# Edge counts of a graph layer: one Vector operation makes a batch's four target one-hots, into one of two sets of buffers chosen by the batch number's parity

## The chip, the cores and the metric

The program runs on one core of a Trainium2 chip. The metric is the device time of one execution in microseconds (us). TensorE is called PE in the profile, VectorE DVE, ScalarE ACT, GpSimd POOL and SyncE SP; PEld is TensorE's weight load.

## What is computed

The reference adds the outputs of several layers on 1250 nodes of 1024 features. The change lies in the first graph layer, whose core is this, with 40000 edges sorted by `dst`:

```python
h = x @ W
al = h @ a_l
ar = h @ a_r
e = jnp.exp(-jax.nn.leaky_relu(al[src] + ar[dst], negative_slope=0.1))
rowsum = jax.ops.segment_sum(e, src, num_segments=N)
h_prime = jax.ops.segment_sum(e[:, None] * h[dst], src, num_segments=N)
h_prime = h_prime / (rowsum[:, None] + EPS)
```

The weight of an edge depends on its source and target alone. So the kernel counts how many edges run from each source node to each target node, a 1250 x 1250 matrix of counts, multiplies it by the weights, and does both sums as matrix products.

## The kernel before

The kernel is a row of phases with a barrier between them. The change touches `phase_edges0`, which counts the edges. The 1250 nodes are `NT` = 10 tiles of `P` = 125 targets (outer loop over `d`). The edges are 80 batches of 500, and a batch is `SUB` = 4 parts of 125 edges, one edge in each partition. A table in memory gives for each tile the first batch that has a target in it (`lo`), how many batches there are (`cnt`), and the batches done in the tiles before (`base`). A batch whose targets lie in two tiles is done in both.

For each part `q` the Vector engine makes two one-hot matrices in float16. Both compare a row of node numbers (`iota16`) with one number in each partition, that of the edge's node, held as float32 in `dst_f` and `src_f`:

- `ohd[:, q, :]`, 125 wide: which target of the tile is the edge's (L695)
- `ohs[:, q, :]`, 1250 wide: which node is the edge's source (L697)

The tensor engine then adds the transposed target one-hot times the source one-hot to the counts: three matmuls of 500, 500 and 250 columns into three PSUM banks, with `ohd[:, q, :]` as the weights (L740). A tile's counts are opened and closed by matmuls with zero weights (L734, L744).

Two semaphores order the work. `s_oh` counts parts whose one-hots are made; PE waits for it before a part. `s_used` counts parts that PE has finished, and starts at 4; before part number `u` the Vector engine waits until it has reached `u + 1`, that is, until PE has finished part `u - 4`, which used the same buffers. So there are four pairs of buffers, one for each `q`, used again by every batch.

After the one-hots of tile `d` the Vector engine runs `weighted(d - 1)`: it takes the smaller of two exponentials that ScalarE made (L682) and multiplies the three banks of counts by it (L685). In that time it makes no one-hots.

A wait in this program language is put on the next instruction of the engine. `hold(eng)` is an increment of a semaphore that nobody reads (L235): a wait ahead of it is then taken by an instruction of its own, and not by the one after it, whose address comes from registers.

`falls`, `stage2` and `stage3` are scratch memory: the second half of `stage2` holds one of the exponentials.

Of the kernel before, what the change touches and what calls it, by code (L numbers as in the profile page):

```python
# [16 lines left out]
F16 = mybir.dt.float16  # L17
# [3 lines left out]
ALU = mybir.AluOpType  # L21
ACT = mybir.ActivationFunctionType
AX = mybir.AxisListType
ds = bass.ds

N = 1250
P = 125
# [7 lines left out]
SUB = 4  # L35
# [48 lines left out]
def build(nc, A, out, stop=99):  # L84

    with ExitStack() as ctx:
        def sb(name, shape, dt=F32):
            return ctx.enter_context(nc.sbuf_tensor(name, shape, dt))
# [3 lines left out]
        def sem(name):  # L92

            phase_sems.append(nc.alloc_semaphore(name=name))
            return phase_sems[-1]
# [24 lines left out]
        featA, bigB, bigC, ring, stage1, stage2, stage3, stage4, more = [sb(name, shape) for name, shape in shapes]  # L120
# [12 lines left out]
        iota16 = sb("iota16", [P, N], F16)  # L133
        src_i = sb("src_i", [P, NB * SUB], I32)
        src_f, dst_f = more[0:P, 0:NB * SUB], more[0:P, NB * SUB:2 * NB * SUB]
# [97 lines left out]
        def hold(eng):  # L233

            eng.sem_inc(idle, 1)  # L235
# [401 lines left out]
        def batches(eng, d):  # L637

            return [eng.value_load(table[0:1, i, ds(d, 1)], min_val=0, max_val=(NB - 1, NB, NB * NT)[i])
                    for i in range(3)]  # L640

        def batch(lo, r, past=0):

            return nc.s_assert_within(lo + r, 0, NB - 1 + past, skip_runtime_bounds_check_because="the table keeps "
                                      "first <= NB - 1 and first + count <= NB")

        def phase_edges0():

            s_dg, s_al, s_alb, s_ez, s_c, s_free, s_oh, s_used, s_own = (sem("e0_" + x) for x in (
                "diag", "al", "alb", "expz", "count", "free", "onehot", "used", "own"))
            al, ar = small[0:P, 128:128 + NT], small[0:P, 144:144 + NT]
            minus_ar = [small[0:P, 160 + 16 * i:160 + 16 * i + NT] for i in range(2)]
            ohs = stage1[0:P, :].bitcast(F16)[:, 0:SUB * N].rearrange("p (q n) -> p q n", q=SUB)
            ohd = stage2[0:P, :].bitcast(F16)[:, 0:SUB * P].rearrange("p (q n) -> p q n", q=SUB)
            alb = stage3[0:P, 0:N]
            zero16 = gatT[0:P, 0, 0:P // 2 + 1].bitcast(F16)[:, 0:P]
            diag = gatT[0:P, 1, 0:N].rearrange("p (t n) -> p t n", t=NT)  # L660
            falls = [(stage2[0:P, 256:256 + N], stage3[0:P, N:2 * N]),
                     (more[0:P, 2 * NB * SUB:2 * NB * SUB + N], stage4[0:P, N:2 * N])]
            emat = bigC[0:P, 0:NT * N].rearrange("p (t n) -> p t n", t=NT)
            counts = lambda d: [bank[3 * (d % 2) + ch][0:P, 0:w] for ch, (a, w) in enumerate(FCH)]
            with nc.Block() as block:  # L665
                @block.vector
                def _(dve):
                    st = Steps(dve, s_own)
                    nc.vector.memset(zero16, 0.0)
                    nc.vector.tensor_tensor(diag, ident[0:P, 0:P].rearrange("p (o n) -> p o n", o=1)  # L670
                                            .to_broadcast([P, NT, P]),
                                            al.rearrange("p (t o) -> p t o", o=1).to_broadcast([P, NT, P]),
                                            ALU.mult).then_inc(s_dg, 1)
                    for i, slope in enumerate((1.0, 0.1)):
                        last = nc.vector.tensor_scalar(minus_ar[i], ar, -slope, None, ALU.mult)
                    last.then_inc(s_dg, 1)

                    def weighted(d):

                        e1, e2 = falls[d % 2]  # L680
                        dve.wait_ge(s_ez, d + 1)
                        st.link(nc.vector.tensor_tensor(e1, e1, e2, ALU.min))  # L682
                        dve.wait_ge(s_c, d + 1)
                        for (a, w), count in zip(FCH, counts(d)):
                            m = nc.vector.tensor_tensor(emat[:, d, a:a + w], count, e1[:, a:a + w], ALU.mult)  # L685
                        m.then_inc(s_free, 1)

                    for d in range(NT):
                        lo, cnt, base = batches(dve, d)
                        with dve.Fori(0, cnt) as r:  # L690
                            for q in range(SUB):
                                u = (base + r) * SUB + q
                                j = batch(lo, r) * SUB + q
                                dve.wait_ge(s_used, u + 1)
                                nc.vector.tensor_scalar(ohd[:, q, :], iota16[:, d * P:(d + 1) * P], dst_f[:, ds(j, 1)],  # L695
                                                        None, ALU.is_equal)
                                nc.vector.tensor_scalar(ohs[:, q, :], iota16[:], src_f[:, ds(j, 1)], None,  # L697
                                                        ALU.is_equal).then_inc(s_oh, 1)
                        if d:
                            weighted(d - 1)  # L700
                    weighted(NT - 1)

                @block.scalar
                def _(act):

                    act.wait_ge(s_al, 1)
                    for ch, (a, w) in enumerate(FCH):
                        nc.scalar.copy(alb[:, a:a + w], bank[5 + ch][0:P, 0:w]).then_inc(s_alb, 1)
                    act.wait_ge(s_dg, 2)
                    act.wait_ge(s_alb, 3)  # L710
                    for d in range(NT):
                        if d >= 2:
                            act.wait_ge(s_free, d - 1)
                        for i, slope in enumerate((1.0, 0.1)):
                            last = nc.scalar.activation(falls[d % 2][i], alb, ACT.Exp, bias=minus_ar[i][:, d:d + 1],
                                                        scale=-slope)
                        last.then_inc(s_ez, 1)

                @block.tensor
                def _(pe):  # L720
                    pe.wait_ge(s_dg, 1)
                    for t in range(NT):
                        m = nc.tensor.matmul(bank[5 + t // 4][0:P, (t % 4) * P:(t % 4 + 1) * P], ones[0:P, 0:P],
                                             diag[:, t, :], start=True, stop=True)
                    m.then_inc(s_al, 1)
                    pe.sem_inc(s_used, SUB)
                    for d in range(NT):
                        lo, cnt, base = batches(pe, d)
                        if d == 1:
                            pe.wait_ge(s_alb, 3)  # L730
                        if d >= 2:
                            pe.wait_ge(s_free, d - 1)
                        for (a, w), count in zip(FCH, counts(d)):
                            nc.tensor.matmul(count, zero16, iota16[:, a:a + w], start=True, stop=False,  # L734
                                             skip_group_check=True)
                        with pe.Fori(0, cnt) as r:
                            for q in range(SUB):
                                pe.wait_ge(s_oh, (base + r) * SUB + q + 1)
                                for (a, w), count in zip(FCH, counts(d)):
                                    m = nc.tensor.matmul(count, ohd[:, q, :], ohs[:, q, a:a + w],  # L740
                                                         start=False, stop=False, skip_group_check=True)
                                m.then_inc(s_used, 1)
                        for (a, w), count in zip(FCH, counts(d)):
                            m = nc.tensor.matmul(count, zero16, iota16[:, a:a + w], start=False,  # L744
                                                 stop=True, skip_group_check=True)
                        m.then_inc(s_c, 1)
# [1865 lines left out]
        if stop >= 3:  # L2612
            phase_edges0()
# [68 lines left out]
```

## Time and profile before

| | |
|---|---|
| median of 3 runs | 3712.2 us (3708.32 to 3713.29) |
| the profiled execution | 3712.91 us |
| its span, first to last instruction | 3711.2 us |
| mean granted TensorE clock | 0.885 |
| PE busy | 2926.9 us, 79% |
| DVE busy | 1849.2 us, 50% |
| the counting loop | 233 to 489 us of the span |

A row of a timeline gives the start and the length of a group of instructions in us, the engine, the line, the operation, what it writes and reads, how many there are, and in brackets how long the engine stood idle before it and what ended that. Rows named DVEq, ACTq or PEldq are instructions of an engine's sequencer, such as register arithmetic. "issue" stands where the trace shows nothing that was waited for.

### The profile page before, as it was taken

Reading aid. Unit: us, or ns where it says so; the run is one execution under the profiler, and the core shown is the slowest. Engines: PE = TensorE matmul, PEld = TensorE weight load, DVE = VectorE, ACT = ScalarE, POOL = GpSimd, SP = SyncE. Lnnn points to the kernel's source line nnn. Section 1 sums busy time; section 2 is a strip of 40 time slices with the busy share of each in tenths; the row PEclk is TensorE's granted clock in tenths of the full one; section 3 lists DMA queues with packets and bytes.
Section 4 is the critical chain, followed back from the end, with each engine's and each line's share of the span. In section 5 each row is a group of like instructions: output and inputs, shape, how many; then the busy total and the mean of one; then the engine's idle time right before and its main releaser. Section 6 shows DMA issues by size and latency. Waiting matters only on the chain. (4 is left out here: it accounts for less than half of the span.)

```text
span 3711.2 us, 52243 instructions
## 1 busy us (share of the span) xinstructions
PE 2926.9 (79%) x15844; PEld 2393.8 (65%) x15845; DVE 1849.2 (50%) x3192; ACT 790.0 (21%) x1430; POOL 489.0 (13%) x470
## 2 busy tenths in 40 slices
PE   2999899699998777069994638978888888679577
PEld 2865478588987645056662537867768777659545
DVE  4079941255445434832223447766566666352433
ACT  1110111222321021011221123333333333130111
POOL 0000000000000000000112034544344343000000
PEclk9999999899998879558997669999999999889778
DMA  4000012111114101134754243333233233541001
GB/s 145 27 23 0 1 40 57 37 37 38 35 48 139 45 12 56 57 128 160 280 199 129 77 91 99 95 83 91 76 81 88 72 87 82 146 95 35 23 23 61
DMA packets 208996, 287.30 MB, mean 77 GB/s; under 512 B 45158, under 2 KB 168787, under 8 KB 207769
## 3 DMA queue, kind: packets, MB, share of 16 engines
q1 hardware_dynamic: 149430, 194.42, 17.9%
q0 software_dynamic: 54320, 71.87, 7.2%
q10 hardware_dynamic: 5040, 18.35, 1.2%
q8 instruction: 119, 1.95, 0.2%
q14 instruction: 87, 0.71, 0.1%
HBM read 218.33 MB, written 64.60 MB: 76 GB/s over the span
## 5 line engine op out<-in xcount | busy, mean ns | idle before, releaser
L2151 POOL DMA_INDIRECT bigB<-XL,edge_ix x320 | 406.1, 1269 | 146.2 <-issue 73.1
L567 PE MATMUL banks<-ident,stage 125*128 125x125 f32 x400 | 85.0, 386 | 318.9 <-DVEq L529 310.2
L2191 PE MATMUL banks<-bigB,bigC 125*128 x960 | 264.5, 422 | 49.6 <-ACT bigC L2285 47.9
L577 PE MATMUL banks<-stage_r,featA_r 128*125 128x256 f32 x960 | 271.8, 283 | 21.4 <-DVE bigB_r L1297 13.1
L567 PEld LDWEIGHTS banks<-ident,stage 125*128 125x128 f32 x400 | 68.8, 203 | 335.3 <-issue 300.6
L1690 POOL DMA_INDIRECT featA<-XN,tok_i x35 | 33.0, 944 | 1904.5 <-POOLq L1473 1659.6
L577 PE MATMUL banks<-stage_r,bigB_r 128*125 128x256 f32 x960 | 272.1, 283 | 0.0
L2191 PEld LDWEIGHTS banks<-bigB,bigC 125*128 125x128 f32 x960 | 192.2, 205 | 101.1 <-issue 66.7
L577 PE MATMUL banks<-ring_r,featA_r 128*125 128x256 f32 (+1 forms) x800 | 246.0, 307 | 0.0
L740 PE MATMUL banks<-stage 125*125 125x500 f16 (+1 forms) x1068 | 221.8, 361 | 4.7 <-DVE stage L697 4.7
L577 PEld LDWEIGHTS banks<-stage_r,featA_r 128*125 128x125 f32 x960 | 180.6, 188 | 22.7 <-issue 22.7
L697 DVE TENSOR_SCALAR stage<-iota,more 125x1250 f16<-125x1250 f16 x356 | 194.4, 546 | 0.0
L740 PEld LDWEIGHTS banks<-stage 125*125 125x125 f16 x1068 | 123.4, 139 | 102.8 <-DVE stage L697 69.0
L577 PEld LDWEIGHTS banks<-stage_r,bigB_r 128*125 128x125 f32 x960 | 180.5, 188 | 0.3 <-issue 0.3
L577 PE MATMUL banks<-ring_r,bigB_r 128*125 128x256 f32 x640 | 179.9, 281 | 0.0
L781 PE MATMUL banks<-bigB,bigC 125*125 125x256 f32 (+1 forms) x800 | 175.4, 382 | 5.0 <-PEq L665 5.0
L781 PEld LDWEIGHTS banks<-bigB,bigC 125*125 125x125 f32 x800 | 151.0, 189 | 29.3 <-issue 5.3
L577 PEld LDWEIGHTS banks<-ring_r,featA_r 128*125 128x125 f32 x800 | 151.8, 190 | 7.6
L2324 ACT ACTIVATE bigC<-bigC x119 | 35.1, 295 | 518.3 <-DVE bigC L2472 518.1
L591 PE MATMUL banks<-ring,featA 128*125 128x256 f32 x640 | 140.3, 383 | 2.0 <-ACTq L615 2.0
L2216 PE MATMUL banks<-bigB_r,featA_r 128*125 128x256 f32 x480 | 135.4, 282 | 0.0
L2178 PE MATMUL banks<-stage_r,bigC_r 125*125 x712 | 113.7, 305 | 27.3 <-DVE bigC_r L2376 20.4
(399 smaller groups left out, 6403.2 us busy)
## 6 DMA issues: line engine op xcount, KB each, us to landing
bigC<-in_L_ffn_W SPq DMA_DIRECT2D x32, 1024.0 KB, 10.5
YS<-featA ACTq DMA_DIRECT2D x35, 512.0 KB, 4.3
bigC<-DR SPq DMA_DIRECT2D x80, 125.0 KB, 3.1
XN<-stage SPq DMA_DIRECT2D x20, 448.0 KB
ring<-in_L_mix_W_qkv SPq DMA_DIRECT2D x8, 1024.0 KB, 7.9
bigB<-XL,edge_ix POOLq DMA_INDIRECT x320, 4.0
KS<-bigC SPq DMA_DIRECT2D x20, 250.0 KB
VS<-bigC SPq DMA_DIRECT2D x20, 250.0 KB
```

The source lines that it names most:

```text
L567: m = nc.tensor.transpose(bank[2 * i + k // 4][:, (k % 4) * P:(k % 4 + 1) * P], y[:, i, k * 128:(k + 1) * 128], ident[0:P, 0:P])
L577: m = nc.tensor.matmul(out_, a, b, start=(i == 0), stop=(i == len(todo) - 1))
L591: m = nc.tensor.matmul(bank[u % 4][0:P, 0:cw], lhs(k, t), w[:, k, :], start=(k == 0), stop=(k == nk - 1))
L697: nc.vector.tensor_scalar(ohs[:, q, :], iota16[:], src_f[:, ds(j, 1)], None, ALU.is_equal).then_inc(s_oh, 1)
L740: m = nc.tensor.matmul(count, ohd[:, q, :], ohs[:, q, a:a + w], start=False, stop=False, skip_group_check=True)
L781: m = nc.tensor.matmul(bank[u % 4][0:P, 0:width], emat[:, d, t * P:(t + 1) * P], tokH[:, d, first:first + width], start=(d == 0), stop=(d ...
L1690: nc.gpsimd.indirect_dma_start(out=xg[t % 4], out_offset=None, in_=XN, in_offset=bass.IndirectOffsetOnAxis(ap=tok_i[:, t:t + 1].bitcast(U3 ...
L2151: nc.gpsimd.indirect_dma_start(out=xg[:, (k * 4 + g) * XW:(k * 4 + g + 1) * XW], out_offset=None, in_=XL, in_offset=bass.IndirectOffsetOnA ...
L2178: m = nc.tensor.matmul(bank[g // 2][0:P, (g % 2) * HID:(g % 2 + 1) * HID], oht[:, g * P:(g + 1) * P], sq(x[:, ds(t, 1), :]), start=False, ...
L2191: m = nc.tensor.matmul(sq(banks[:, ds((i + 2) % 3 + 5, 1), 0:XW]), pts[:, g, :], xg[:, ds(at * 4 * XW + g * XW, XW)], start=(g == 0), stop ...
L2216: m = nc.tensor.matmul(to, *((a, b) if what == "q" else (b, a)), start=(i == 0), stop=(i == len(todo) - 1), skip_group_check=True)
L2324: nc.scalar.activation(cs[:, ds(i % 4, 1)], negm[:, ds(w, 1)], ACT.Exp, scale=-1.0, bias=mnew).then_inc(s_cs, 1)
```

## The change

The target one-hots are laid out in two sets of four (500 numbers each), and the scratch behind them moves from column 256 to column 512 of `stage2`. At `q == 0`, behind the wait that is there already and a `hold`, one `tensor_tensor` compares the tile's 125 node numbers with the four target columns of the batch, both operands spread out by broadcasts, and writes the set `(base + r) % 2`. The four `tensor_scalar` of 125 elements are gone. The four `tensor_scalar` of 1250 elements stay, each behind its wait. On PE each part's wait is now taken by a `hold`, and the weights' address comes from the register with the parity.

```diff
-            ohd = stage2[0:P, :].bitcast(F16)[:, 0:SUB * P].rearrange("p (q n) -> p q n", q=SUB)
+            ohd = stage2[0:P, :].bitcast(F16)[:, 0:2 * SUB * P].rearrange("p (i n) -> p i n", i=2)
-            falls = [(stage2[0:P, 256:256 + N], stage3[0:P, N:2 * N]),
+            falls = [(stage2[0:P, 512:512 + N], stage3[0:P, N:2 * N]),
...
                                 dve.wait_ge(s_used, u + 1)
-                                nc.vector.tensor_scalar(ohd[:, q, :], iota16[:, d * P:(d + 1) * P], dst_f[:, ds(j, 1)],
-                                                        None, ALU.is_equal)
+                                if q == 0:
+                                    hold(dve)
+                                    nc.vector.tensor_tensor(
+                                        ohd[:, ds((base + r) % 2, 1), :].rearrange("p o (q n) -> p (o q) n", q=SUB),
+                                        iota16[:, d * P:(d + 1) * P].rearrange("p (o n) -> p o n", o=1)
+                                        .to_broadcast([P, SUB, P]),
+                                        dst_f[:, ds(j, SUB)].rearrange("p (q o) -> p q o", o=1).to_broadcast([P, SUB, P]),
+                                        ALU.is_equal)
                                 nc.vector.tensor_scalar(ohs[:, q, :], iota16[:], src_f[:, ds(j, 1)], None,
                                                         ALU.is_equal).then_inc(s_oh, 1)
...
                                 pe.wait_ge(s_oh, (base + r) * SUB + q + 1)
+                                hold(pe)
+                                target = ohd[:, ds((base + r) % 2, 1), q * P:(q + 1) * P].rearrange("p o n -> p (o n)")
                                 for (a, w), count in zip(FCH, counts(d)):
-                                    m = nc.tensor.matmul(count, ohd[:, q, :], ohs[:, q, a:a + w],
+                                    m = nc.tensor.matmul(count, target, ohs[:, q, a:a + w],
                                                          start=False, stop=False, skip_group_check=True)
                                 m.then_inc(s_used, 1)
```

## Rows read from the trace of the kernel before

**Rows 1.** The page: the span, busy time by engine, and the span in 40 slices.

```profile
span 3711.2 us, 52243 instructions
...
PE 2926.9 (79%) x15844; PEld 2393.8 (65%) x15845; DVE 1849.2 (50%) x3192; ACT 790.0 (21%) x1430; POOL 489.0 (13%) x470
...
PE   2999899699998777069994638978888888679577
...
DVE  4079941255445434832223447766566666352433
```

**Rows 2.** Busy time in the counting loop: us and count of each engine, granted clock, DMA.

```profile
core 0: us, PE busy (x) PEld busy (x) DVE busy (x) ACT busy (x) POOL busy (x), PEclk, DMA share, GB/s
233.00:490.00 257.00, 237.61 (x1145) 134.13 (x1145) 246.31 (x745) 28.15 (x24) 0.00 (x0) 0.96 0.00 0
```

**Rows 3.** Groups of instructions by line, 230 to 495 us: busy us, mean ns | idle before.

```profile
L740 PE MATMUL banks<-stage 125*125 125x500 f16 x712 | 220.6, 404 | 4.7 <-DVE stage L697 4.7
L697 DVE TENSOR_SCALAR stage<-iota,more 125x1250 f16<-125x1250 f16 x356 | 194.4, 546 | 0.0
...
L695 DVE TENSOR_SCALAR stage<-iota,more 125x125 f16<-125x125 f16 x356 | 90.8, 255 | 11.0 <-issue 5.0 <-PE banks L740 4.4 <-PEq L726 1.0
```

**Rows 4.** Waits in 235 to 488 us: total us, times, longest us.

```profile
PEld banks L740 <- DVE stage L697: 68.4, 292, 0.9
...
DVE stage L695 <- PE banks L740: 4.4, 5, 2.5
```

**Rows 5.** Timeline of DVE and PE's loads in the loop, 339.8 to 345.5 us.

```profile
339.85 0.26 DVE L695 TENSOR_SCALAR stage<-iota,more 125x125 f16<-125x125 f16 x1 [0.33 <-PE banks L740]
...
340.05 4.73 PEld L740 LDWEIGHTS banks<-stage 125*125 125x125 f16 x27
340.52 0.26 DVE L695 TENSOR_SCALAR stage<-iota,more 125x125 f16<-125x125 f16 x1
340.69 0.54 DVE L697 TENSOR_SCALAR stage<-iota,more 125x1250 f16<-125x1250 f16 x1
341.15 0.25 DVE L695 TENSOR_SCALAR stage<-iota,more 125x125 f16<-125x125 f16 x1
...
344.40 0.54 DVE L697 TENSOR_SCALAR stage<-iota,more 125x1250 f16<-125x1250 f16 x1
344.85 0.25 DVE L695 TENSOR_SCALAR stage<-iota,more 125x125 f16<-125x125 f16 x1
344.99 0.40 PEld L740 LDWEIGHTS banks<-stage 125*125 125x125 f16 x3 [0.22 <-DVE stage L697]
...
345.47 0.26 DVE L695 TENSOR_SCALAR stage<-iota,more 125x125 f16<-125x125 f16 x1
```

**Rows 6.** One part on PE: its first weight load, and its last two matmuls.

```profile
341.65 0.14 PEld L740 LDWEIGHTS banks<-stage 125*125 125x125 f16 x1
...
341.97 0.48 PE L740 MATMUL banks<-stage 125*125 125x500 f16 x2
```

**Rows 7.** `tensor_tensor` with broadcast operands in the routing phase, and one in graph layer two.

```profile
1654.85 2.83 DVE L1590 TENSOR_TENSOR stage<-iota,stage 125x2560 f16<-125x2560 f16 x1
1657.59 0.95 DVE L1594 TENSOR_TENSOR stage<-iota,stage 125x350 f16<-125x350 f16 x2
...
L1594 DVE TENSOR_TENSOR stage<-iota,stage x2: 516/516/517, 1657.6 to 1658.0; 125x350 f16<-125x350 f16 x2
...
2783.44 1.29 DVE L2387 TENSOR_TENSOR bigC<-bigB,banks 125x512 f32<-125x512 f32 x2
```

**Rows 8.** Timeline in graph layer two, round instructions that stand behind a `hold`.

```profile
2773.94 0.16 DVE L2472 TENSOR_TENSOR bigC<-bigC 128x1 f32<-128x1 f32 x1 [0.27 <-DVE bigC L2468]
2774.09 0.59 ACT L2285 COPY bigC<-banks 125x512 f32<-125x512 f32 x1 [1.29 <-PE banks L2246]
...
2774.62 0.72 DVE L2402 SCALAR_TENSOR_TENSOR bigC<-bigC,banks  x2 [0.51 <-issue]
...
2775.15 0.19 PEld L2191 LDWEIGHTS banks<-bigB,bigC 125*128 125x128 f32 x1 [1.39 <-issue]
...
2785.95 0.16 DVE L2472 TENSOR_TENSOR bigC<-bigC 128x1 f32<-128x1 f32 x1 [0.27 <-DVE bigC L2468]
...
2786.44 0.30 ACT L2324 ACTIVATE bigC<-bigC  x1 [8.05 <-DVE bigC L2472]
```

**Rows 9.** Register instructions of such lines: ns min/median/max.

```profile
L2402 DVEq FUSED_REGOPS  x484: 65/116/174, 2219.3 to 3194.3; - x162
...
L2191 PEldq FUSED_REGOPS  x480: 46/46/122, 2217.0 to 3191.8; - x160
...
L2324 ACTq FUSED_REGOPS  x119: 100/109/137, 2219.3 to 3186.6; - x119
L2324 ACTq ALU_OP  x119: 35/38/38, 2219.5 to 3186.8; - x119
...
L2472 DVEq FUSED_REGOPS  x119: 74/80/91, 2218.9 to 3186.1; - x119
```

**Rows 10.** Busy time and granted clock of four stretches, columns as in rows 2.

```profile
336.30:339.70 3.40, 3.40 (x12) 2.26 (x11) 3.14 (x10) 0.60 (x1) 0.00 (x0) 0.51 0.00 0
346.00:349.00 3.00, 3.00 (x17) 1.55 (x16) 3.00 (x11) 0.00 (x0) 0.00 (x0) 1.00 0.00 0
2700.00:2800.00 100.00, 82.39 (x469) 70.29 (x468) 67.01 (x126) 35.19 (x75) 39.24 (x39) 0.95 0.31 84
2900.00:3000.00 100.00, 81.09 (x430) 67.86 (x429) 64.61 (x129) 36.68 (x80) 40.70 (x40) 0.97 0.32 82
```

## The prediction

> **What bounds the kernel now.** I began with the page [rows 1]: PE is busy for 79% of the span and DVE for 50%, but in the second and third of the 40 slices DVE stands at 9 and more, and that is the counting loop. Then I took that stretch by itself [rows 2]: of 257 us DVE is busy for 246.3 us and PE for 237.6 us, and no DMA moves anything. Nothing runs beside this phase and a barrier ends it, so what the loop gains or loses goes to the end of the span one for one. The groups [rows 3] say what fills it: 356 target one-hots (L695) and 356 source one-hots (L697), so 356 / 4 = 89 rounds of the inner loop over the ten tiles. The waits [rows 4] say who sets the pace: PE's weight loads waited for L697 292 times, DVE waited for PE 5 times, 4.4 us in all, of which 2.5 us at the very start.
>
> The timeline [rows 5] gives the pace itself. From the L695 at 340.52 to that at 345.47 are eight parts: 4.95 / 8 = 0.619 us a part, 2.476 us a round. In it L695 takes 0.165 us from its start to L697's start (340.52 to 340.69; its record of 255 ns overlaps the next), and L697 0.457 us (340.69 to 341.15). PE could do a part in 27 loads over 4.73 us, nine parts in about 4.8: 0.53 us, while it caught up. So DVE binds, and PE has 0.09 us in hand on each part.
>
> **Part one, DVE's own work.** Four L695 go: 4 x 0.165 = 0.66 us a round. One `tensor_tensor` of 500 elements comes. Its nearest rows are the ones with the same operands, float16 numbers broadcast against a float32 column [rows 7]: 2826 ns for 2560 elements and 516 ns for 350, so 1.045 ns an element, and 516 + 150 x 1.045 = 673 ns for 500. Two of 350 in a row took 0.95 us, so the second began 0.43 us after the first, 0.08 before its end; I take 673 - 80 = 0.59 us from start to start (the 512-element pair in the same rows, 1.29 us for two, gives 0.61). DVE's own work is then 0.59 + 4 x 0.457 = 2.42 us a round in place of 2.476: 0.06 us less, 89 x 0.06 = 5 us over the loop, if nothing else held it.
>
> The Trainium skill ("VectorE: DVE Perf Modes", the section on the TRN2 errata) prices an operation out of on-chip memory at 58 cycles and the element count over the mode's speed-up. By it a small one-hot is (58 + 125 / 4) / 0.96 = 93 ns, four are 0.37 us, the merged one is 558 / 0.96 = 0.58 us, and the merge would cost 0.21 us a round, 19 us, in this part alone. The trace disagrees on the small ones, which take 165 ns each [rows 5], and agrees on the large.
>
> **Part two, the wait on DVE.** The wait at `q == 0` is for PE to have finished the part 0 of the round before. Only `ohs[:, 0, :]` needs it; with two sets the target one-hots would need the round before that. But the merged operation stands behind it, and so do, on the same queue, the four L697 and through them PE. That closes a ring: L697 of part 0 ends, PE starts the part, PE ends it, DVE passes the wait, makes the target one-hots, makes the source one-hots of part 0. One turn of the ring is one round. Its terms:
> - From the end of L697 to PE's first weight load. Now it is 0.05 us (344.40 + 0.54 to 344.99 [rows 5]), since the load itself carries the wait. With `hold` the sequencer takes the wait, then works out an address, then loads. The nearest row has two register instructions there: the ScalarE copy ends at 2774.09 + 0.59 = 2774.68, the load starts at 2775.15, 0.47 us [rows 8]. Here one address serves all three matmuls, so I count one such instruction. A register instruction more is worth 0.51 - 0.27 = 0.24 us on DVE [rows 8], and PE's (46 ns median) are some two thirds or less of DVE's (116 ns) [rows 9]: 0.47 - 0.16 = 0.31 us. Ends: 0.05 and 0.47.
> - The part on PE: load at 341.65, last two matmuls from 341.97 for 0.48 us [rows 6]: 342.45 - 341.65 = 0.80 us.
> - From PE's end to the merged operation. Behind a `hold` DVE started 0.27 us after what it waited for with one register instruction (L2472), and 0.51 us with two long ones for three addresses (2773.94 + 0.16 to 2774.62, L2402) [rows 8, 9]. Here there are two addresses, one with a modulo, as on ScalarE in L2324: 0.33 us there (2786.11 to 2786.44), with 109 and 38 ns of register work [rows 9]. I take 0.40 us for DVE's slower sequencer. Ends: 0.27 and 0.51.
> - The merged operation to L697: 0.59 us. L697 to its end: 0.54 us.
>
> Sum: 0.31 + 0.80 + 0.40 + 0.59 + 0.54 = 2.64 us a round. That is more than DVE's own 2.42 and than 2.476 now. Now the same ring is 0.05 + 0.80 + some 0.2 + 0.165 + 0.54 = 1.8 us (the 0.2, the wait riding on L695's register instruction, is my estimate, under the 0.27 of rows 8), so it has 0.7 us of slack in a round, which is why PE is hardly waited for.
>
> Parts 1 to 3 don't close a ring of their own: their L697 follow each other at 0.457 us, and PE has them at 0.53 us a part, well before each slot is wanted again. Their PE `hold`s hide in the same way: a register chain of 0.31 us lies under the 0.53 us of the part before it.
>
> **Part three, the rest.** Ten rounds, the first of each tile, have no turn of the ring before them (DVE has been in `weighted`, PE is done): they take 2.42 us, 10 x 0.055 = 0.6 us less. The other 79 take 2.64: 79 x 0.164 = 13.0 us more. After the pauses for `weighted` TensorE runs at the lower level (granted 0.51 of full speed, 1.2 GHz, for 3.4 us [rows 10]). There PE's term doubles, 0.8 us more for about one round; I estimate four such stretches, 3.2 us, against the 4.4 - 2.5 = 1.9 us that DVE waits in them now: 1.3 us. The moved scratch and the wider buffer cost nothing, since neither changes what runs. Sum: 13.0 - 0.6 + 1.3 = 13.7 us. Against the profiled execution (span 3711.2, whole 3712.91) this is 3726.6 us; that execution lies 0.7 us above the median of 3712.2, so I predict 3726 us, the loop 14 us longer.
>
> **The rivals.**
> - *The ring doesn't bind.* If both register chains are short (0.05 to 0.2 on PE, 0.27 on DVE), the ring is 2.25 to 2.42 us and DVE's own 2.42 us holds: -5 us, 3707 us. For it: the 0.27 us row of L2472. Against it: the PE rows behind a `hold`. A ring of 2.476 us is where nothing changes; 2.56 us is where the loss passes 0.2%. Chance 0.15.
> - *Both chains are long*, with two register instructions on each side: 0.47 + 0.80 + 0.51 + 0.60 + 0.54 = 2.92 us, 79 x 0.44 - 0.6 + 1.3 = 36 us, 3748 us. Chance 0.15.
> - *The clock.* PE's share of array time in a round goes from 4 x 0.53 / 2.476 = 0.86 to 0.80. If the clock fell for half the loop, PE would take twice 0.53 us a part, 4.2 us a round there: 44 x (4.2 - 2.64) = 69 us on top of the 14, about 3795 us. Against it: stretches with PE busy for 81 to 82% keep 0.95 to 0.97 [rows 10]. Chance 0.04.
> - *The merged operation runs at two elements a cycle.* Then it takes about 0.33 us, the ring 2.38, DVE's own work 2.16: 79 x 0.10 = 8 us less and more at the tiles' starts, 3703 us. The 1.045 ns an element of the same operand kinds [rows 7] speaks against it. The skill ("VectorE: DVE Perf Modes", the perf-mode tier table) grants a `tensor_tensor` double speed with 16-bit operands alone, and one here is float32; rows 7 agree. Chance 0.03.
> - *It doesn't do what it says*: the compiler sets up more per round than I count, or a set is never the other one. The time is then somewhere in the range. Chance 0.03, spread over the others.
>
> **How the numbers follow.** The forecast, a ring of 2.52 to 2.76 us, 3716 to 3736 us, has 0.60. A measurement here can tell 0.2%, 7.4 us, from no change. Faster by more: the double speed and a little of the first rival, 0.05. Within it, 3704.8 to 3719.6: most of the first rival, and the forecast's short end (a ring under 2.56), 0.22. Slower: 0.73. The range goes from the first rival's 3707 to the second's 3748; outside it are the clock, the double speed and half a case more.
>
> **What would show it.** In the changed kernel's trace a round should last 2.6 to 2.7 us from one merged operation to the next. DVE should stand idle 0.2 us or so before each merged operation, put down to PE or to issue, and none before L697. PE's loads should wait about 0.5 us once a round, ahead of part 0, and hardly at all ahead of parts 1 to 3. The merged operation should last about 0.67 us. DVE's busy time in the loop should fall while the loop lengthens. If the round is 2.42 us with no idle time on DVE, my ring is wrong; if the gap ahead of the merged operation is over 0.4 us, the chains are long; if the granted clock in the loop is under 0.9, it is the clock.

## The result, and the profile after

The changed kernel is slower: 3720.55 us (median of 12 runs, 3712.77 to 3731.76) against 3711.84 us (12 runs), a ratio of 1.0029 with a 95% interval of 1.0020 to 1.0039. I had forecast 3726 us and slower. The profiled execution has a span of 3718.9 us, 7.7 us more than before.

The page and the groups of the counting loop, kernel after; columns as in rows 1 and 3:

```profile
span 3718.9 us, 52599 instructions
...
PE 2922.3 (79%) x15844; PEld 2406.8 (65%) x15845; DVE 1848.1 (50%) x2925; ACT 790.1 (21%) x1430; POOL 488.1 (13%) x470
```

```profile
L748 PE MATMUL banks<-stage 125*125 125x500 f16 x696 | 203.4, 393 | 33.0 <-DVE stage L703 32.6 <-issue 0.3
L703 DVE TENSOR_SCALAR stage<-iota,more 125x1250 f16<-125x1250 f16 x350 | 167.6, 541 | 2.8 <-PE banks L748 2.6
...
L697 DVE TENSOR_TENSOR stage<-iota,more 125x500 f16 x88 | 59.8, 679 | 26.0 <-PE banks L748 8.6 <-issue 8.2 <-PEq L732 1.3
```

These answer to [rows 3]. PE's idle time ahead of its matmuls of 500 columns was 4.7 us and is 33.0 us, DVE's ahead of the target one-hots was 11.0 us and is 26.0 us. Both engines now stand still more, though DVE has less to do: each waits for the other in turn. The merged operation lasts 679 ns; I had 673.

A round in the steady part, timeline of DVE, PE and PE's loads, kernel after:

```profile
348.30 0.68 DVE L697 TENSOR_TENSOR stage<-iota,more 125x500 f16 x1 [0.42 <-PE banks L748]
348.90 1.91 DVE L703 TENSOR_SCALAR stage<-iota,more 125x1250 f16<-125x1250 f16 x4
349.78 2.00 PEld L748 LDWEIGHTS banks<-stage 125*125 x12 [0.63 <-issue]
...
350.04 0.48 PE L748 MATMUL banks<-stage 125*125 125x500 f16 x2
...
350.93 0.68 DVE L697 TENSOR_TENSOR stage<-iota,more 125x500 f16 x1
351.53 0.99 DVE L703 TENSOR_SCALAR stage<-iota,more 125x1250 f16<-125x1250 f16 x2
...
352.45 1.26 PEld L748 LDWEIGHTS banks<-stage 125*125 x8 [0.67 <-issue]
```

From one merged operation to the next, 348.30 to 350.93, are 2.63 us. The ring can be read off: the first L703 starts at 348.90 and ends 0.54 later, PE's first load starts at 349.78 (0.33 us on), part 0 ends at 350.04 + 0.48 = 350.52 (0.75 us on), the merged operation starts at 350.93 (0.41 us on), and the next L703 at 351.53 (0.60 us on). The four L703 end at 348.90 + 1.91 = 350.81, and the merged operation could have started about then. The signs that I had named are there: over 72 rounds DVE stands idle for 0.13 us (median) ahead of the merged operation, and PE's loads wait once a round, for 0.63 us (median).

### The profile page after: what moved, and what is told of

The parts are those of the page before. It is cut to its first block and busy times, and to the rows that moved or that the text cites. A ratio compares the mean times of both kernels' runs of the same rounds, so it can differ in the third digit from the quotient of the medians.

```text
span 3718.9 us, 52599 instructions
## 1 busy us (share of the span) xinstructions
PE 2922.3 (79%) x15844; PEld 2406.8 (65%) x15845; DVE 1848.1 (50%) x2925; ACT 790.1 (21%) x1430; POOL 488.1 (13%) x470
## 5 line engine op out<-in xcount | busy, mean ns | idle before, releaser
L748 PEld LDWEIGHTS banks<-stage 125*125 x1068 | 136.4, 141 | 114.2 <-issue 69.2
L703 DVE TENSOR_SCALAR stage<-iota,more 125x1250 f16<-125x1250 f16 x356 | 170.4, 541 | 2.8 <-PE banks L748 2.6
L591 PEld LDWEIGHTS banks<-ring,featA 128*125 128x125 f32 x640 | 122.0, 191 | 21.8 <-ACTq L615 3.1
```

What stands on the lines that cost most here:

```text
L591: m = nc.tensor.matmul(bank[u % 4][0:P, 0:cw], lhs(k, t), w[:, k, :], start=(k == 0), stop=(k == nk - 1))
L748: m = nc.tensor.matmul(count, target, ohs[:, q, a:a + w], start=False, stop=False, skip_group_check=True)
```

## The experiments

All are timed in five rounds; ratios are to the kernel before.

**1. Each Vector operation behind its own wait.** The wait for part 0 of the round before goes behind the merged operation, which keeps the weaker one that its buffers need.

```diff
-                                dve.wait_ge(s_used, u + 1)
                                 if q == 0:
+                                    dve.wait_ge(s_used, u + 1)
                                     hold(dve)
                                     nc.vector.tensor_tensor(...)
+                                dve.wait_ge(s_used, u + 2)
                                 nc.vector.tensor_scalar(ohs[:, q, :], ...)
...
-                    pe.sem_inc(s_used, SUB)
+                    pe.sem_inc(s_used, SUB + 1)
```

> The changed kernel with each Vector operation behind the wait that its own buffer needs: the merged one waits until PE has finished the last part of the round before last (one part less than now), and the wait for part 0 of the round before stands behind it, ahead of the first source one-hot. No instruction goes. Theory (the ring: one-hot of part 0, PE's part, the wait, the merged operation, the one-hot): the ring no longer holds the merged operation, the remaining one is 0.33 + 0.75 + 0.04 + 0.11 + 0.54 = 1.8 us, so DVE's own 0.60 + 4 x 0.457 = 2.42 us is the round in place of 2.63, and the time is about 80 x 0.21 = 17 us below the changed kernel, 4 us below the one before, about 3707 us. Rival one (the merged operation or its registers are slow by themselves, 2.63 us is DVE's own pace): the round stays 2.63 and the time stays 3720. Rival two (PE with its waits and register addresses can't do a part in 0.53 us): the round stays, and PE is busy without a gap.

Measured: 3708.66 us, ratio 0.9997 (0.9988 to 1.0006). Timeline of DVE:

```profile
350.13 0.67 DVE L697 TENSOR_TENSOR stage<-iota,more 125x500 f16 x1
350.72 1.90 DVE L704 TENSOR_SCALAR stage<-iota,more 125x1250 f16<-125x1250 f16 x4
352.54 0.67 DVE L697 TENSOR_TENSOR stage<-iota,more 125x500 f16 x1
```

The round is 352.54 - 350.13 = 2.41 us, DVE's own pace as forecast (2.42), with no instruction taken away and one wait added. So the merged operation and its registers are not slow by themselves; the place of the wait set the pace. The two rivals fall. The last product of counts and weights (L685) starts at 497.4 us in this trace, 16.9 us earlier than in the changed kernel's (514.3), as forecast. The total fell by 12 us and not by 17; the rest was lost behind the loop, which the traces of runs 7 to 10 bear on.

**2 and 3. The holds taken away,** first PE's, then both. The waits then ride on the register instruction that follows.

```diff
-                                hold(pe)
                                 target = ohd[:, ds((base + r) % 2, 1), q * P:(q + 1) * P]...
```

> The changed kernel without the hold on PE: the wait rides on the register instruction that works out the weights' address. Theory (ring): the term from the source one-hot's end to PE's first load falls from 0.33 us to 0.04 + 0.09 + 0.05 = 0.19, the round from 2.63 to about 2.49 us, 80 x 0.14 = 11 us less than the changed kernel: 3709 to 3713 us. Rival (the round is DVE's own pace): no change in the round.

> As the run before, and without the hold on the Vector engine, whose wait then rides on the first register instruction of the merged operation. Theory (ring): 0.41 us from PE's end to the merged operation falls to about 0.31, the ring to 2.39 us, under DVE's own 2.42, which then is the round: 3707 to 3710 us. Rival (DVE's own pace is 2.63 us): no change in the round, 3720 us.

Measured: without PE's hold 3707.34 us, 0.9991 (0.9982 to 1.0000); without both 3705.45 us, 0.9980 (0.9972 to 0.9989). Timelines of DVE, first the kernel without PE's hold, then that without both:

```profile
350.36 0.68 DVE L697 TENSOR_TENSOR stage<-iota,more 125x500 f16 x1
350.95 1.91 DVE L703 TENSOR_SCALAR stage<-iota,more 125x1250 f16<-125x1250 f16 x4
352.84 0.68 DVE L697 TENSOR_TENSOR stage<-iota,more 125x500 f16 x1
```

```profile
350.25 0.67 DVE L696 TENSOR_TENSOR stage<-iota,more 125x500 f16 x1
350.84 1.90 DVE L702 TENSOR_SCALAR stage<-iota,more 125x1250 f16<-125x1250 f16 x4
352.66 0.67 DVE L696 TENSOR_TENSOR stage<-iota,more 125x500 f16 x1
```

The rounds are 2.48 us (expected 2.49) and 2.41 us (expected DVE's own 2.42). PE works for 4 x 0.53 us of the changed kernel's 2.63 and so has 0.5 us to spare in each round. Even so its hold was worth 0.15 us of the round, because it lay in the ring. Once the ring is under 2.41 us a shorter one brings nothing.

**4. The hold on PE in the kernel before.**

```diff
                                 pe.wait_ge(s_oh, (base + r) * SUB + q + 1)
+                                hold(pe)
                                 for (a, w), count in zip(FCH, counts(d)):
```

> The kernel before with the hold on PE ahead of each part, and nothing else. Theory (ring): in the kernel before the ring has 0.7 us of slack in a round, so 0.1 to 0.15 us more between a one-hot and its part on PE costs nothing but once at each tile's start: the round stays 2.47 us, time 3711 to 3714 us. Rival (a hold on PE costs its length in every part): 4 x 0.1 us a round, 36 us more, 3747 us.

Measured: 3705.65 us, 0.9985 (0.9976 to 0.9994). Timeline of DVE, four parts of a round:

```profile
345.18 0.25 DVE L695 TENSOR_SCALAR stage<-iota,more 125x125 f16<-125x125 f16 x1
...
347.65 0.25 DVE L695 TENSOR_SCALAR stage<-iota,more 125x125 f16<-125x125 f16 x1
```

The round is 2.47 us as in [rows 5], so the same hold costs nothing where the ring has slack. But the total is 5 us lower, which neither theory had. That is the subject of runs 7 to 10.

**5. Four small operations in the merged one's place,** behind the same wait and hold.

```diff
-                                    nc.vector.tensor_tensor(ohd[:, ds((base + r) % 2, 1), :]..., ALU.is_equal)
+                                    for k in range(SUB):
+                                        nc.vector.tensor_scalar(
+                                            ohd[:, ds((base + r) % 2, 1), k * P:(k + 1) * P]...,
+                                            iota16[:, d * P:(d + 1) * P], dst_f[:, ds(j + k, 1)], None, ALU.is_equal)
```

> The changed kernel with four operations of 125 elements in the merged one's place, behind the same wait and hold, writing the same set. It tells the merged operation from its place. Theory (ring): the merged one's 0.60 us becomes four small ones at 0.165 to 0.23 us (each now has its own register work): 0.66 to 0.92, so the round is 2.70 to 2.95 us, and the time 5 to 26 us above the changed kernel, 3726 to 3746. Rival (the slow part is the merged operation's form): the round falls back to the 2.47 us of the kernel before, 3712 us.

Measured: 3738.09 us, 1.0073 (1.0060 to 1.0087). Timeline of DVE:

```profile
262.35 0.77 DVE L698 TENSOR_SCALAR stage<-iota,more 125x125 f16 x4 [0.21 <-issue]
263.04 1.90 DVE L701 TENSOR_SCALAR stage<-iota,more 125x1250 f16<-125x1250 f16 x4
265.17 0.77 DVE L698 TENSOR_SCALAR stage<-iota,more 125x125 f16 x4 [0.23 <-issue]
```

The round is 265.17 - 262.35 = 2.82 us, inside the expected 2.70 to 2.95. The four small ones take 0.69 us from start to start (262.35 to 263.04), the merged one 0.60: merging is a small gain by itself, and its place behind the wait is what costs. By my estimate from the formula of the Trainium skill ("VectorE: DVE Perf Modes", the section on the TRN2 errata) four small ones take 0.37 us and the merged one 0.58; the run bears out the second (0.60) and not the first (0.69). The round is 0.19 us longer than the changed kernel's, of which the one-hots are 0.09. As much lies ahead of them: from the end of PE's part to the first of them are 0.50 us, where there were 0.41, and DVE's first register instruction there takes 0.22 us in place of 0.14 (medians).

**6. Target one-hots on ScalarE,** which is busy for 28 us of the loop's 257 [rows 2]: absolute difference to the edge's target, then relu(1 - x). First all four parts, then parts 2 and 3 alone, with parts 0 and 1 left on DVE as in the kernel before. This is ScalarE's part of the second; on PE a wait for ScalarE's semaphore comes ahead of part 2 (ahead of part 0 in the first).

```diff
+                        with act.Fori(0, cnt) as r:
+                            act.wait_ge(s_used, (base + r) * SUB + 1)
+                            act.wait_ge(s_ohd, base + r + 1)
+                            hold(act)
+                            for k in (2, 3):
+                                last = nc.scalar.activation(far[:, (k - 2) * P:(k - 1) * P], iota16[:, d * P:(d + 1) * P],
+                                                            ACT.Abs, scale=-1.0,
+                                                            bias=dst_f[:, ds(batch(lo, r) * SUB + k, 1)])
+                            last.then_inc(s_far, 1)
+                            act.wait_ge(s_far, base + r + 1)
+                            hold(act)
+                            nc.scalar.activation(two[:, ds((base + r) % 2, 1), :]..., far,
+                                                 ACT.Relu, scale=-1.0, bias=ones[0:P, 0:1]).then_inc(s_ohd, 1)
```

> The target one-hots are made on ScalarE, which is idle in this loop: four absolute differences of 125 and one relu(1 - x) of 500 a round, into the two sets, with a semaphore of their own; the Vector engine makes source one-hots only. Theory: DVE needs 4 x 0.457 = 1.83 us a round, ScalarE about 4 x 0.22 + 0.6 + 0.3 = 1.8 us, and PE, with 4 x 0.534 = 2.14 us, becomes the bound: 80 x (2.47 - 2.16) = 25 us less than the kernel before, about 3687 us. Rival one (ScalarE's operations are slower than that): its round, about 2.6 us, holds the loop, 3720 us. Rival two (the lower clock in more stretches): the loop gives back half.

> The target one-hots of parts 0 and 1 stay on the Vector engine as in the kernel before, those of parts 2 and 3 go to ScalarE (two absolute differences and one relu(1 - x) of 250), two sets by parity. DVE then has 4 x 0.457 + 2 x 0.165 = 2.16 us a round, PE 2.14, and ScalarE, by the trace of the run in which it made all four (2.45 us a round: four of 0.29, one of 0.71, and waits), about 2 x 0.29 + 0.5 + 0.6 = 1.7 us. Theory: the round is 2.2 us in place of 2.47, 80 x 0.27 = 21 us less than the kernel before, about 3690 us. Rival: ScalarE's exponentials (2.7 us a tile) and its waits hold PE at each tile's start, some 2 us a tile given back: 3705 us.

Measured: all four on ScalarE 3719.83 us, 1.0027 (1.0016 to 1.0037); two of four 3680.36 us, 0.9917 (0.9904 to 0.9931), 1.1% faster than the changed kernel by the two ratios. Timeline of ScalarE with all four, then of DVE and of ScalarE with two:

```profile
356.32 0.71 ACT L724 ACTIVATE stage<-stage,ones 125x500 f16 x1 [0.24 <-ACT stage L718]
357.25 1.27 ACT L718 ACTIVATE stage<-iota,more 125x125 f16<-125x125 f16 x4 [0.22 <-ACT stage L724]
358.77 0.71 ACT L724 ACTIVATE stage<-stage,ones 125x500 f16 x1 [0.24 <-ACT stage L718]
360.12 1.27 ACT L718 ACTIVATE stage<-iota,more 125x125 f16<-125x125 f16 x4 [0.64 <-PE banks L758]
361.63 0.71 ACT L724 ACTIVATE stage<-stage,ones 125x500 f16 x1 [0.24 <-ACT stage L718]
```

```profile
257.93 0.26 DVE L698 TENSOR_SCALAR stage<-iota,more 125x125 f16<-125x125 f16 x1
258.09 1.46 DVE L700 TENSOR_SCALAR stage<-iota,more 125x1250 f16<-125x1250 f16 x3
...
260.07 0.26 DVE L698 TENSOR_SCALAR stage<-iota,more 125x125 f16<-125x125 f16 x1
```

```profile
258.98 0.69 ACT L722 ACTIVATE stage<-iota,more 125x125 f16<-125x125 f16 x2 [0.69 <-PE banks L764]
259.93 0.51 ACT L728 ACTIVATE stage<-stage,ones 125x250 f16 x1 [0.26 <-ACT stage L722]
261.12 0.69 ACT L722 ACTIVATE stage<-iota,more 125x125 f16<-125x125 f16 x2 [0.68 <-PE banks L764]
```

With all four, ScalarE's own work in a round is 358.77 - 356.32 = 2.45 us, not the 1.8 I had expected: a one-hot of 125 takes 0.29 us from start to start and not 0.22, the relu 0.71, and two waits of 0.22 to 0.25 us lie between them. In every second round it also waits for PE to have finished the round before last, so that the next is 361.63 - 358.77 = 2.86 us, and the pace is 2.65 us. In the whole trace there are 47 such waits, 30.1 us in all. That is the first rival, with its round of about 2.6 us and its 3720. With two, the loads are even: DVE's round is 260.07 - 257.93 = 2.14 us, the pace of PE too, and ScalarE waits for PE for 0.68 us of it. The last product of counts and weights then starts at 472.9 us, 21.4 us earlier than the mean of the two traces of the kernel before (494.9 and 493.8), where I had 21 us. But the total is 30 us lower and not 21: in the trace most of the rest lies in graph layer two, the subject of the next runs, which is 9 to 10 us shorter.

**7 to 10. The rest of the span.** The loop alone doesn't explain the total. In the traces of the changed kernel the last product of counts and weights (L685) starts 19.4 us later than before (494.9 and 514.3 us), but the span is 7.7 us longer. Comparing the traces phase by phase, most of the difference is in graph layer two. I ran both kernels again, and the kernel before with 40 holds at the head of the counting phase, outside the loop, on PE or on DVE:

```diff
+                    for _ in range(40):
+                        hold(pe)
                     pe.wait_ge(s_dg, 1)
```

> The kernel before, unchanged, for a second trace of it. Its counting phase should last 263 us again and its round 2.47 us. What is asked is the rest of the span: in the first pair of traces the changed kernel's phase is 19.4 us longer and its span 7.7 us, because graph layer two came out 13.4 us shorter. Theory one (chance: other clock drops in each execution): that layer varies between traces of the same kernel by as much, 1012 to 1026 us. Theory two (the change makes it shorter): it is 1026 us again within 3 us.

> The changed kernel, unchanged, for a second trace of it. Phase 282 us and round 2.63 us again. Theory one (chance): graph layer two somewhere in 1010 to 1030 us. Theory two (the change makes it shorter): 1012 us within 3 us.

> The kernel before with 40 holds (increments of the unread semaphore) on PE at the head of the counting phase, where PE waits several us for DVE anyway; the loop is not touched. 40 instructions is what the hold in every part added to PE's program, where the total came out 0.15% lower although the counting phase was 0.3 us longer. Theory one (only the place of the later code in the program matters): graph layer two gives some 1019 us in place of 1025.5 as there, and the time is about 3706. Theory two (the holds in the loop did it, through what they change in the counting phase): nothing changes, 1025 us and 3710 to 3712.

> The same 40 holds at the head of the Vector engine's part of the counting phase; they take 1 to 4 us there, since DVE's first operations start the phase. Theory one (place of the code): graph layer two moves by a few us, one way or the other, and by another amount than with the holds on PE. Theory two: it stays at 1025 us and the time rises by the 1 to 4 us of the holds.

Measured: before again 3709.79 us, 0.9998 (0.9989 to 1.0007); after again 3720.6 us, 1.0029 (1.0020 to 1.0038); holds on PE 3710.41 us, 0.9997 (0.9988 to 1.0006); holds on DVE 3717.09 us, 1.0013 (1.0003 to 1.0022).

One operation of layer two stands in each of its 80 steps (L2449 of the kernel before). Its row in the view by line gives the first and last start. In this order: before, before again, after, after again, the hold in PE's loop, 40 holds on PE, 40 holds on DVE:

```profile
L2449 DVE SCALAR_TENSOR_TENSOR bigC<-bigC,bigB x80: 692/693/695, 2214.2 to 3179.2; 125x512 f32<-125x512 f32 x80
```

```profile
L2449 DVE SCALAR_TENSOR_TENSOR bigC<-bigC,bigB x80: 692/693/694, 2214.4 to 3178.2; 125x512 f32<-125x512 f32 x80
```

```profile
L2457 DVE SCALAR_TENSOR_TENSOR bigC<-bigC,bigB x80: 692/693/696, 2233.3 to 3185.8; 125x512 f32<-125x512 f32 x80
```

```profile
L2457 DVE SCALAR_TENSOR_TENSOR bigC<-bigC,bigB x80: 692/693/696, 2233.3 to 3187.6; 125x512 f32<-125x512 f32 x80
```

```profile
L2450 DVE SCALAR_TENSOR_TENSOR bigC<-bigC,bigB x80: 692/692/695, 2211.8 to 3170.2; 125x512 f32<-125x512 f32 x80
```

```profile
L2451 DVE SCALAR_TENSOR_TENSOR bigC<-bigC,bigB x80: 692/693/694, 2217.5 to 3176.7; 125x512 f32<-125x512 f32 x80
```

```profile
L2451 DVE SCALAR_TENSOR_TENSOR bigC<-bigC,bigB x80: 692/693/695, 2219.8 to 3184.4; 125x512 f32<-125x512 f32 x80
```

The first to the last of the 80 are 79 steps. They take 965.0 and 963.8 us in the two traces of the kernel before, 952.5 and 954.3 in the two of the changed kernel, 958.4 with the hold in PE's loop, 959.2 with 40 holds on PE, 964.6 with 40 on DVE. So it is not chance: a kernel's own traces agree within 2 us, and the changed kernel's 79 steps are 9.5 to 12.5 us shorter, though not one of their lines was touched. Nor is it the ring: in run 1, where the ring doesn't bind, they take 955.6 us. The later start alone doesn't explain it either: both kinds of 40 holds delay the layer by 3 to 6 us, and only those on PE shorten it. Step by step much of the gain sits in a few places that repeat. The 41st step is 19.8 and 20.2 us in the kernel before, 15.8 and 15.7 after, 16.7 and 17.1 with the two kinds of hold on PE, 20.1 with those on DVE. The 21st, another first step of a chunk of twenty, behaves alike: 14.1 and 13.5, then 11.2 and 12.1, 12.5 and 11.7, 13.9.

Two rows of PE in the 41st step, and that step's busy time and clock as in rows 10, in each the kernel before and then the one after:

```profile
2665.62 2.06 PE L2178 MATMUL banks<-stage_r,bigC_r 125*125 x8 [2.68 <-issue]
```

```profile
2675.59 2.07 PE L2186 MATMUL banks<-stage_r,bigC_r 125*125 x8
```

```profile
2664.40:2684.20 19.80, 16.72 (x77) 14.57 (x77) 8.48 (x18) 5.72 (x11) 5.01 (x5) 0.83 0.23 61
```

```profile
2677.30:2693.10 15.80, 13.96 (x71) 11.94 (x70) 8.53 (x18) 5.72 (x11) 5.00 (x5) 0.96 0.33 77
```

Before, PE stands idle there for 2.7 us with nothing that the trace shows it to wait for; with 40 holds on DVE it is 2.9 us, and in the changed kernel and with 40 holds on PE that idle time is gone. The granted clock in the step is 0.83 before, 0.82 with the holds on DVE, 0.89 with those on PE and 0.96 in the changed kernel. Whether the clock follows from the idle time or is a cause beside it is not shown.

What the kernels with the shorter step have in common is that PE's program is longer ahead of this layer. That holds for all runs here: the ten traces with a longer program on PE have 15.7 to 17.7 us in the 41st step, the three with PE's program as it was have 19.8 to 20.2. For holds that stand outside the loop it rests on one trace of one kernel, 959.2 against 965.0 and 963.8 us. PE's program is not all of it: the changed kernel, run 1 and run 5 have the same one, but for a starting value, and take 952.5 and 954.3, 955.6, and 958.2 us. By what means a longer program does it (where the code comes to lie when it is loaded, for one) stays open.

Of the theories on the 40 holds, the first held on PE for the layer and missed the total by 4 us (about 3706 forecast, 3710.41 measured), because the holds were not hidden: PE's first matmul of the phase came 4.5 us later. On DVE the second held: the layer stayed as it was, and the total rose by 6 us, of which the loop's start, 5 us later, is the most.

## Why the prediction was right, and where it was not

**The steps that held.** DVE's own round without the ring was forecast at 2.42 us and is 2.41 (run 1). The ring was forecast at 2.64 us and is 2.63. Its terms, forecast and measured as medians over 72 rounds of the trace after: from the one-hot's end to PE's load 0.31 and 0.33 us, the part on PE 0.80 and 0.75, from its end to the merged operation 0.40 and 0.41, the merged operation 0.59 and 0.60, the source one-hot 0.54 and 0.54. The part on PE was too long by 0.05 because I measured it [rows 6] in a stretch where the array was still busy with the part before; when it is idle, the first matmul starts with the load. Runs 1 to 4 tell the ring from its rivals: each cut in it moved the round by what it should, down to DVE's own pace and no further, and the same hold where the ring has slack moved nothing in the round.

**A slip in reading.** The slices of the page in which DVE stands at 9 are the fourth and fifth, and not the second and third; nothing was worked out from that.

**The mis-sized terms in the loop.** The loop grew by 19.4 us in the first trace and 17.2 us in the second (L685 last at 493.8 and 511.0 us), where I had 13.7. I measured the distances from one round's first source one-hot to the next, 88 in each kernel, in the first pair of traces:
- Rounds within a tile at full clock: mean 2.474 us before (74) and 2.633 after (72). For 80 distances 0.159 x 80 = 12.7 us; I had 13.0.
- The eight distances with `weighted` in them: from 6.18 to 6.35 us (means), 1.4 us in all. I had -0.6, since I counted DVE's operations and left out that at a tile's start the merged one waits for a hold and a longer register chain: DVE's longest idle time put down to issue rose from 0.6 to 0.9 us.
- The rest: 6 distances before with 6.0 us above a normal round, 8 after with 11.0 us above one. Two in each are the very start and the first change of tile, 0.7 us more in all; the others are those at the lower clock, 4 before with 2.3 us and 6 after with 6.5. I had 1.3 us for the lower clock and it is 4.3; in the second pair of traces it is 2.3 (3 distances with 2.0 us, 4 with 4.3).

The lower clock is the term that failed most. Two stretches, busy time as in rows 10, kernel after:

```profile
371.40:378.00 6.60, 6.04 (x17) 3.84 (x18) 4.43 (x10) 0.81 (x1) 0.00 (x0) 0.50 0.00 0
344.10:347.40 3.30, 3.30 (x11) 2.00 (x10) 2.47 (x6) 0.00 (x0) 0.00 (x0) 0.50 0.00 0
```

I had assumed four stretches of 3.4 us. The changed kernel had 20.4 us at 1.2 GHz in the loop after its start, two of the stretches 6.8 us long, where the kernel before had 13.6 us; in the second traces it was 13.6 us against 10.2.

**The step that was missing.** I wrote that what the loop gains or loses goes to the end of the span one for one. It did not: the spans grew by 7.7 and 7.3 us where the loops grew by 19.4 and 17.2, and about as much as is missing, 10 to 12 us, came back in graph layer two. It goes with the longer program on PE and not with the ring; how is open. The forecast of 3726 us lies 5 us above the measured time with two errors that partly cancel, the loop 4 to 6 us too short and the rest some 10 us too long. That the total came so near was luck; the round, and with it the sign of the loop, was right by its own terms.

**The rivals.** DVE alone (2.42 us) became true only in runs 1 and 3. Long chains on both sides (2.92 us) did not happen: PE has one register instruction behind its hold, DVE two. The granted clock in the loop was 0.95 to 0.96, so the lower clock did not hold for half the loop, as that rival had it; its share is the 2 to 4 us above. The merged operation did not run at double speed: it lasts 679 ns, where that rival had 0.33 us.

## What to carry to other kernels

Before an operation is moved to the front of a round, ask which wait it will stand behind and whether it needs that one; walk the ring from the waiting engine through the other and back, and compare its length with each engine's own round. A wait, a hold or a register chain is free while the ring is shorter than the slower engine's work, and counts in full from then on. And when DVE binds and ScalarE is mostly idle, a share of the work moved there (here half of the target one-hots) brought what merging could not.

## What the runs showed that I had not expected

- 40 instructions more in PE's program, outside any loop, went with a layer 1.9 ms later that was 5 us shorter (965.0 and 963.8 to 959.2 us), the changed kernel's longer program with one 10 to 12 us shorter. Effects of 0.1 to 0.3% in a kernel of this size can come from such a shift alone; only the trace of the phase in question tells.
- A hold on PE takes 0.15 us when many stand in a row (40 starts in the trace from 230.73 to 236.67 us), as much as the one in the ring was worth. On DVE it takes 0.09 us. PE's first matmul of the counting phase, before and with 40 holds on PE:

```profile
232.33 4.56 PE L723 MATMUL banks<-stage,ones 125*125 125x125 f32 x20 [5.33 <-DVE stage L670]
```

```profile
236.78 4.54 PE L725 MATMUL banks<-stage,ones 125*125 125x125 f32 x20 [9.83 <-issue]
```

- ScalarE needs 0.29 us from start to start for an operation of 125 elements, and DVE 0.165 to 0.17 us.
